# A graph layer on one core: the constant row of the one-hot comparison moves from SBUF to PSUM

## The chip, the core and the metric

The kernel runs on one core of one Trainium2 chip. Its engines are TensorE (PE: matmuls and transposes), VectorE (DVE), ScalarE (ACT), GpSimd (POOL, which here mainly issues indirect DMAs) and SyncE (SP, which issues plain DMAs). SBUF and PSUM are the two on-chip memories of 128 partitions; only matmuls, VectorE and ScalarE touch PSUM. The metric is the device time of one execution in microseconds (us), as the median of several runs.

## The reference, cut to what is computed

There are 6250 nodes with 256 features, and 100000 edges with a source and a destination node, sorted by destination.

```
neighbors  = x[dst]                                # 100000 x 256
h          = relu(neighbors @ fc_w + fc_b)
aggregated = max(segment_max(h, src, 6250), 0)
y          = x + concat([x, aggregated]) @ wm
out        = layernorm(y)                          # over the 256 features
```

## The kernel before, in words

**Products first.** Since `relu(x[dst] @ fc_w + fc_b)` depends only on the node, TensorE first computes `h` for every node (50 tiles of 125 nodes; transposes at L388, products at L406 and L407) and stores it to the table `h_rows` in HBM. TensorE may begin when POOL has added the identity to the weights (L351), written the constant row `iota` (L352, the numbers 0 to 127 along the free dimension, the same in each partition, bf16 in SBUF) and set `eps` (L353): all three stand behind one semaphore, `s_wcat`.

**Sort.** Meanwhile VectorE sorts the edges by source with a bitonic network (L697, L698: minimum and maximum of two halves). The last seven levels need transposes by TensorE, and ScalarE copies the results (L594 to L601). The sort's keys go to HBM and come back as `srt`, 782 rounds of 128 edges.

**The rounds.** One round is one gather and one step of a running maximum. POOL issues an indirect DMA (L364) that brings 128 rows of `h_rows` into a slot of `ring`, and VectorE computes `runmax = max(previous runmax * same_now, ring)` (L893) on 128x256 f32. Rounds go in halves of 17 (`HR`), 46 halves in all, and POOL runs one half ahead: it waits only for the staging of a half's neighbour numbers (`nbr_now`, L606, ScalarE, after VectorE has finished the half that used these slots before). The 17 gathers of a half signal in groups of 5, 5, 4 and 3. SP stores each finished group of `runmax` (L321).

**One-hots.** At the start of each half VectorE also builds two one-hot matrices for its 17 rounds: L868 compares `iota` (128 columns, repeated 17 times) with `node_p` (each value repeated 128 times) and writes `hot_p`, 128x2176 bf16; L870 does the same with 50 columns into `hot_i`, 128x850 bf16. TensorE multiplies them (L512) to count the edges of each node, between products of `x` with its weights (L492, evacuated by ScalarE at L615 into `base`). The order on VectorE is the order of the program: one-hots of a half, then its 17 steps. In the last half but one both remaining pairs of one-hots are built.

**Tail.** The counts tell which row of the running maximum ends each node. POOL gathers these rows (L382), TensorE transposes and multiplies them (L546, L555), VectorE adds the product in PSUM to `base` in SBUF (L937) and takes the statistics (L944), ScalarE normalises, SP stores.

**PSUM.** `tp`, `bp`, `xt_ps` and `mm_ps` take two banks each. The second bank of `bp` serves the sort's transposes, then one product of 128 columns (`wrow_ps`, L504), then nothing until the tail.

Of the kernel before, what the change touches and what calls it, by code (L numbers as in the profile page):

```python
# [21 lines left out]
BF16 = mybir.dt.bfloat16  # L22
I32 = mybir.dt.int32

P = 128
# [4 lines left out]
NT = NODES // NP  # L30
# [7 lines left out]
HALF = W // 2  # L38
# [7 lines left out]
HR = 17  # L46
# [17 lines left out]
C_ID, C_TRI, C_IOTA, C_SIGN, C_ROW, C_ONE = 0, P, 2 * P, 3 * P, 3 * P + 8, 4 * P  # L64
# [3 lines left out]
def build(nc, x, src, dst, fc_w, fc_b, wm, consts, out):  # L68
    assert NP * NT == NODES and AHEAD >= 2 and NP * EC == EDGES and 2 * HR * BODIES == ROUNDS and EC <= W
    ctx = ExitStack()  # L70
    with ctx:
        def sb(name, shape, dt):
            return ctx.enter_context(nc.sbuf_tensor(name, shape, dt))

        def ps(name, shape):
            return ctx.enter_context(nc.psum_tensor(name, shape, F32))

        def sem(name):
            return ctx.enter_context(nc.semaphore(name))
# [9 lines left out]
        cst = sb("cst", [P, C_ALL], F32)  # L89
# [12 lines left out]
        node_i = sb("node_i", [P, ROUNDS], BF16)  # L102
        nbr_now = sb("nbr_now", [P, 2, HR], I32)
        same_now = sb("same_now", [P, 2, HR], F32)
        iota = sb("iota", [P, P], BF16)
        hot_p = sb("hot_p", [P, 2, HR, P], BF16)
        hot_i = sb("hot_i", [P, 2, HR, NT], BF16)
        col = sb("col", [P, 16], F32)
# [36 lines left out]
        bp = ps("bp", [P, W])  # L145
# [4 lines left out]
        z_ps = bp[:, 0:D]  # L150
        wrow_ps = bp[:, HALF:HALF + P]
        carry_ps = xt_ps[:, 0, 0:D]

        y_ps = [mm_ps[:, 0, 0:D], mm_ps[:, 1, 0:D], bp[:, 0:D], bp[:, HALF:HALF + D], tp[:, 0:D]]

# [12 lines left out]
        s_wcat = sem("w_cat_ready")  # L168
# [25 lines left out]
        s_tab = [sem(f"table_stored_{h}") for h in range(2)]  # L194

        s_tab_end = [sem(f"last_group_stored_{h}") for h in range(2)]
        s_hot = sem("onehots_ready")
        s_hot_free = sem("onehots_free")
        s_cnt = sem("count_steps")
# [144 lines left out]
        @block.gpsimd  # L344
        def _(pool):

            pool.wait_ge(s_consts, 16)
            pool.wait_ge(s_weights, 64)
            for c in range(DC):
                diag = w_cat[:, c, D + c * P:D + (c + 1) * P]  # L350
                pool.tensor_tensor(diag, diag, ident, ALU.add)  # L351
            pool.tensor_copy(iota[:, :], cst[:, C_IOTA:C_IOTA + P])  # L352
            pool.memset(eps[:, :], EPS).then_inc(s_wcat, 1)  # L353

            for s in range(2):
                pool.wait_ge(s_h_st[s], 32 * (GROUPS // 2))
            with pool.Fori(0, BODIES) as i:
                for h in range(2):

                    pool.wait_ge(s_staged, 2 * i + h + 1)  # L360
                    pool.sem_inc(s_pool, 1)
                    for g, rounds in enumerate(GROUPS_OF_ROUNDS):
                        for r in rounds:
                            pool.indirect_dma_start(  # L364
                                ring[:, h * HR + r, :], None, h_dram,
                                bass.IndirectOffsetOnAxis(ap=nbr_now[:, h, r:r + 1], axis=0)).then_inc(s_rows[h][g], 16)


            for h in range(2):
                pool.wait_ge(s_tab[h], 16 + 16 * (len(GROUPS_OF_ROUNDS) - 1) * BODIES)  # L370
            pool.wait_ge(s_tab_end[0], 16 + 16 * BODIES)
            pool.indirect_dma_start(first_rows, None, table[0:FIX0, :],
                                    bass.IndirectOffsetOnAxis(ap=first_at[:, :], axis=0)).then_inc(s_first, 16)

            pool.wait_ge(s_tab_end[1], 16 + 16 * BODIES)
            pool.wait_ge(s_cnt, CNT_DONE)
            pool.wait_ge(s_fix_st, 16)
            for t in range(NT):
                if t >= 2 * HG:

                    pool.wait_ge(s_at, t - 2 * HG + 1)
                pool.indirect_dma_start(agg[t // HG % 2][:, t % HG, :], None, table,  # L382
                                        bass.IndirectOffsetOnAxis(ap=node_at[:, t:t + 1], axis=0)).then_inc(s_agg[t % (2 * HG)], 16)
# [193 lines left out]
        def _(act):  # L577
# [34 lines left out]
            def base_tile(n, slot):  # L612
                copy_turned(act, s_b_turned, s_b_copied, n, slot)
                act.wait_ge(s_b_mm, n + 1)
                act.copy(base[0:NP, bass.ds(n * D, D)], mm_ps[0:NP, slot, 0:D]).then_inc(s_base, 1)  # L615

            for n in range(2):
                base_tile(n, n)
            act.wait_ge(s_dec, 1)
# [55 lines left out]
        def _(dve):  # L675
# [183 lines left out]
                link(dve.tensor_tensor(node_at[:, :], last, t_b, ALU.add))  # L859


            dve.wait_ge(s_wcat, 1)
            dve.wait_ge(s_same, 2)
            def one_hots(i, h):
                t0 = 2 * HR * i + HR * h

                dve.wait_ge(s_hot_free, 2 * i + h + 1)
                dve.tensor_tensor(hot_p[:, h, :, :], iota[:, :].unsqueeze(1).to_broadcast([P, HR, P]),  # L868
                                  node_p[:, bass.ds(t0, HR)].unsqueeze(2).to_broadcast([P, HR, P]), ALU.is_equal)
                dve.tensor_tensor(hot_i[:, h, :, :], iota[:, 0:NT].unsqueeze(1).to_broadcast([P, HR, NT]),  # L870
                                  node_i[:, bass.ds(t0, HR)].unsqueeze(2).to_broadcast([P, HR, NT]),
                                  ALU.is_equal).then_inc(s_hot, 1)

            def half_of_rounds(i, h, last=False):
                t0 = 2 * HR * i + HR * h

                dve.wait_ge(s_tab[h], 16 * (len(GROUPS_OF_ROUNDS) - 1) * i + 16)
                dve.wait_ge(s_tab_end[h], 16 * i + 16)
                for g, rounds in enumerate(GROUPS_OF_ROUNDS):
                    if g == 0:  # L880
                        if last and h == 1:
                            node_rows()
                        else:
                            one_hots(i, h)
                            if last:

                                one_hots(i, 1)
                    dve.wait_ge(s_rows[h][g], 16 * len(rounds) * i + 16 * len(rounds))
                    for r in rounds:

                        dve.wait_ge(s_acc, t0 + r + 1)
                        slot = h * HR + r
                        dve.scalar_tensor_tensor(out=runmax[:, slot, :], in0=runmax[:, slot - 1 if slot else 2 * HR - 1, :],  # L893
                                                 scalar=same_now[:, h, r:r + 1], in1=ring[:, slot, :],
                                                 op0=ALU.mult, op1=ALU.max).then_inc(s_acc, 1)
# [113 lines left out]
```

## Time and profile before

| quantity | us |
|---|---|
| median of 3 runs | 1447.52 |
| lowest and highest run | 1447.5, 1450.52 |
| span of the profiled execution | 1442.4 |
| products and sort, until the first gather | 281 |
| the rounds (first gather to last) | 1074 |
| the rest | 88 |

The profile is of one execution. Its span runs from the first instruction to the last, and is 5.1 us below the median of the runs, which holds the launch as well. All sums are made against the span, and the 5.1 us are added at the end.

### The profile page before, as it was taken

What the parts mean: (1) busy time and instruction counts of PE and PEld (TensorE: products, weight loads), DVE (VectorE), ACT (ScalarE), POOL (GpSimd) and SP (SyncE); (2) the same over time, 40 slices, a digit from 0 to 9 for tenths busy, and PEclk for the clock granted to TensorE, in tenths of its full rate; (3) what the DMA queues carried; (4) which work ended last, traced back from release to release, by engine and by line L of the source; (5) the groups of instructions that cost most, each with busy time, mean ns of one, the idle gap of its engine ahead of it and who ended that gap; (6) DMA issues with size and microseconds to landing.
All of it is one profiled execution on the core that took longest, in us unless ns stands there. A gap on an engine that the chain in (4) does not pass through costs nothing. (4 is left out here: it accounts for less than half of the span.)

```text
span 1442.4 us, 10213 instructions
## 1 busy us (share of the span) xinstructions
PE 436.4 (30%) x1903; PEld 269.3 (19%) x1903; DVE 798.8 (55%) x1639; ACT 156.2 (11%) x450; POOL 885.6 (61%) x841
## 2 busy tenths in 40 slices
PE   4998756521111212121211112121211111120296
PEld 2554433310010101010100101010101001010175
DVE  6913999855454545545454545455454545455465
ACT  1222222100000000000000000000000000000056
POOL 0000000177777777777777777777777777777574
PEclk9999555555555555555555555555555555555599
DMA  3222110256566565656565665656565655655556
GB/s 89 71 71 72 36 36 18 75 180 206 186 200 200 195 205 188 203 191 205 184 203 183 206 199 189 208 194 200 194 204 183 204 196 190 202 191 195 169 159 190
DMA packets 79707, 240.50 MB, mean 167 GB/s; under 512 B 17822, under 2 KB 24971, under 8 KB 79691
## 3 DMA queue, kind: packets, MB, share of 16 engines
q0 software_dynamic: 39984, 109.24, 26.4%
q1 hardware_dynamic: 39706, 131.09, 25.2%
q14 instruction: 12, 0.09, 0.0%
q8 instruction: 5, 0.08, 0.0%
HBM read 124.30 MB, written 115.95 MB: 167 GB/s over the span
## 5 line engine op out<-in xcount | busy, mean ns | idle before, releaser
L364 POOL DMA_INDIRECT ring<-h_rows,nbr_now x782 | 835.1, 1068 | 500.0 <-ACT nbr_now L606 262.1
L893 DVE SCALAR_TENSOR_TENSOR runmax<-runmax,same_now,ring 128x256 f32<-128x256 f32 x782 | 381.0, 487 | 523.0 <-DMA ring<-h_rows,nbr_now 501.6
L512 PE MATMUL tp<-hot_i,hot_p 128*128 128x50 bf16 x782 | 40.9, 218 | 820.0 <-DVE hot_i L870 820.0
L512 PEld LDWEIGHTS tp<-hot_i,hot_p 128*128 128x128 bf16 x782 | 34.8, 119 | 852.2 <-DVE hot_i L870 852.2
L868 DVE TENSOR_TENSOR hot_p<-iota,node_p 128x2176 bf16<-128x2176 bf16 x46 | 111.4, 2422 | 4.9 <-issue 4.3
L492 PE MATMUL mm_ps<-w_cat,xt 128*125 128x256 f32 x200 | 103.5, 671 | 23.0 <-ACT xt L417 23.0
L697 DVE TENSOR_TENSOR ring<-ring 128x256 f32<-128x256 f32 (+5 forms) x238 | 105.1, 442 | 3.5
L698 DVE TENSOR_TENSOR ring<-ring 128x256 f32<-128x256 f32 (+5 forms) x238 | 104.5, 439 | 0.0
L406 PE MATMUL mm_ps<-w_cat,xt 128*125 128x256 f32 x200 | 93.9, 620 | 0.6
L417 ACT COPY xt<-xt_ps 128x250 f32<-128x250 f32 x150 | 55.3, 369 | 349.6 <-PE xt_ps L388 300.3
L606 ACT COPY nbr_now<-nbr 128x17 int32 (+1 forms) x46 | 9.4, 207 | 643.2 <-DVE runmax L893 643.2
L492 PEld LDWEIGHTS mm_ps<-w_cat,xt 128*125 128x125 f32 x200 | 57.8, 320 | 52.0 <-ACT xt L417 42.5
L406 PEld LDWEIGHTS mm_ps<-w_cat,xt 128*125 128x125 f32 x200 | 55.8, 309 | 21.8 <-issue 7.5
L382 POOL DMA_INDIRECT ring<-running_max,node_at x50 | 47.3, 946 | 20.3 <-issue 11.3
L407 PE MATMUL mm_ps<-bias,cst 1*125 1x256 f32 x100 | 55.9, 656 | 0.0
L870 DVE TENSOR_TENSOR hot_i<-iota,node_i 128x850 bf16<-128x850 bf16 x46 | 47.6, 1036 | 0.0
L388 PE MATMUL xt_ps<-cst,x_again 125*128 125x125 f32 x100 | 33.6, 439 | 34.0 <-DMA x_again<-in_x 28.0
L697 DVE TENSOR_TENSOR ring<-tp,ring 128x256 f32<-128x256 f32 (+1 forms) x15 | 6.1, 406 | 53.7 <-ACT ring L598 53.7
L388 PE MATMUL xt_ps<-cst,runmax 125*128 125x125 f32 x100 | 29.4, 423 | 19.5 <-POOL eps L353 19.5
L432 ACT ACTIVATE runmax<-mm_ps 125x256 f32<-125x256 f32 x50 | 19.2, 384 | 122.6 <-PE mm_ps L407 122.6
L615 ACT COPY base<-mm_ps 125x256 f32 (+1 forms) x50 | 18.6, 373 | 112.1 <-PE mm_ps L492 112.1
L407 PEld LDWEIGHTS mm_ps<-bias,cst 1*125 1x125 f32 x100 | 22.7, 282 | 30.5 <-issue 30.5
(109 smaller groups left out, 364.0 us busy)
## 6 DMA issues: line engine op xcount, KB each, us to landing
running_max<-runmax SPq DMA_DIRECT2D x92, 640.0 KB
running_max<-runmax SPq DMA_DIRECT2D x46, 512.0 KB
running_max<-runmax SPq DMA_DIRECT2D x46, 384.0 KB, 3.1
ring<-h_rows,nbr_now POOLq DMA_INDIRECT x782, 2.9
x_again<-in_x SPq DMA_DIRECT2D x50, 125.0 KB
runmax<-in_x SPq DMA_DIRECT2D x10, 560.0 KB
h_rows<-runmax SPq DMA_DIRECT2D x10, 560.0 KB
out_y<-base SPq DMA_DIRECT2D x10, 560.0 KB
```

Source lines behind the costliest of these rows:

```text
L364: pool.indirect_dma_start(ring[:, h * HR + r, :], None, h_dram, bass.IndirectOffsetOnAxis(ap=nbr_now[:, h, r:r + 1], axis=0)).then_inc(s_r ...
L388: ins = pe.transpose(xt_ps[:, slot, c * P:c * P + NP], rows[0:NP, c * P:(c + 1) * P], ident[0:NP, 0:NP])
L406: pe.matmul(mm_ps[0:NP, slot, 0:D], xt[:, slot, c, 0:NP], w_cat[:, c, 0:D], start=(c == 0), stop=False)
L407: pe.matmul(mm_ps[0:NP, slot, 0:D], ones[0:1, 0:NP], bias[0:1, :], start=False, stop=True).then_inc(s_mm, 1)
L417: act.copy(xt[:, slot, :, 0:NP], xt_ps[:, slot, 0:D].rearrange("p (c n) -> p c n", c=DC)[:, :, 0:NP]).then_inc(copied, 1)
L492: ins = pe.matmul(mm_ps[0:NP, slot, 0:D], xt[:, slot, c, 0:NP], w_cat[:, c, D:2 * D], start=(c == 0), stop=(c == DC - 1))
L512: ins = pe.matmul(cnt_ps, hot_p[:, h, r, :], hot_i[:, h, r, :], start=False, stop=False, skip_group_check=True)
L697: dve.tensor_tensor(out_low, low, high, ALU.min)
L698: return dve.tensor_tensor(out_high, low, high, ALU.max)
L868: dve.tensor_tensor(hot_p[:, h, :, :], iota[:, :].unsqueeze(1).to_broadcast([P, HR, P]), node_p[:, bass.ds(t0, HR)].unsqueeze(2).to_broadc ...
L870: dve.tensor_tensor(hot_i[:, h, :, :], iota[:, 0:NT].unsqueeze(1).to_broadcast([P, HR, NT]), node_i[:, bass.ds(t0, HR)].unsqueeze(2).to_br ...
L893: dve.scalar_tensor_tensor(out=runmax[:, slot, :], in0=runmax[:, slot - 1 if slot else 2 * HR - 1, :], scalar=same_now[:, h, r:r + 1], in1 ...
```

## The change

`iota` in SBUF is dropped, and the same 128 numbers lie in PSUM, in 128 columns of `bp`'s second bank, as f32 (`iota_ps`). POOL no longer writes the row; ScalarE copies it from the constants in SBUF, after the last tile of `h` and ahead of the first tile of `base`, with a semaphore of its own, for which VectorE waits once ahead of the rounds. The two comparisons read their first operand from PSUM; their second operand, their outputs and their shapes stay. Nothing else is changed.

```diff
-        iota = sb("iota", [P, P], BF16)
...
+        iota_ps = bp[:, HALF + P:HALF + 2 * P]
...
+        s_iota = sem("iota_in_psum")
...
-            pool.tensor_copy(iota[:, :], cst[:, C_IOTA:C_IOTA + P])
             pool.memset(eps[:, :], EPS).then_inc(s_wcat, 1)
...
+            act.copy(iota_ps, cst[:, C_IOTA:C_IOTA + P]).then_inc(s_iota, 1)
             for n in range(2):
                 base_tile(n, n)
...
-            dve.wait_ge(s_wcat, 1)
+            dve.wait_ge(s_iota, 1)
             dve.wait_ge(s_same, 2)
...
-                dve.tensor_tensor(hot_p[:, h, :, :], iota[:, :].unsqueeze(1).to_broadcast([P, HR, P]),
+                dve.tensor_tensor(hot_p[:, h, :, :], iota_ps.unsqueeze(1).to_broadcast([P, HR, P]),
                                   node_p[:, bass.ds(t0, HR)].unsqueeze(2).to_broadcast([P, HR, P]), ALU.is_equal)
-                dve.tensor_tensor(hot_i[:, h, :, :], iota[:, 0:NT].unsqueeze(1).to_broadcast([P, HR, NT]),
+                dve.tensor_tensor(hot_i[:, h, :, :], iota_ps[:, 0:NT].unsqueeze(1).to_broadcast([P, HR, NT]),
                                   node_i[:, bass.ds(t0, HR)].unsqueeze(2).to_broadcast([P, HR, NT]),
                                   ALU.is_equal).then_inc(s_hot, 1)
```

The instructions of ScalarE where the products of `h` end and those of `base` begin, in the kernel before (L432 is the evacuation of `h`, L417 the copy of transposed tiles, L615 the evacuation of `base`):

```order
L417 COPY xt<-xt_ps 128x2x125 [waits x_transposed] x2
L432 ACTIVATE runmax<-mm_ps 125x256 [waits h_product_done] x2
L417 COPY xt<-xt_ps 128x2x125 [waits base_x_transposed]
L615 COPY base<-mm_ps 125x256 [waits base_product_done]
L417 COPY xt<-xt_ps 128x2x125 [waits base_x_transposed]
```

The same place on ScalarE in the changed kernel:

```order
L417 COPY xt<-xt_ps 128x2x125 [waits x_transposed] x2
L432 ACTIVATE runmax<-mm_ps 125x256 [waits h_product_done] x2
L617 COPY bp<-cst 128x128
L417 COPY xt<-xt_ps 128x2x125 [waits base_x_transposed]
L615 COPY base<-mm_ps 125x256 [waits base_product_done]
```

One copy of 128x128, which waits for nothing, has come in between the last evacuation of `h` and the first transposed tile of `base`. On POOL one instruction, the cast at L352, is gone from between the weights and `eps`; all other engines issue the same instructions in the same order.

## Rows read from the trace of the kernel before

**Rows 1.** The page: busy us (share) xinstructions; moved GB/s in 40 slices.

```profile
PE 436.4 (30%) x1903; PEld 269.3 (19%) x1903; DVE 798.8 (55%) x1639; ACT 156.2 (11%) x450; POOL 885.6 (61%) x841
...
GB/s 89 71 71 72 36 36 18 75 180 206 186 200 200 195 205 188 203 191 205 184 203 183 206 199 189 208 194 200 194 204 183 204 196 190 202 191 195 169 159 190
```

**Rows 2.** Stretches: length, then PE, PEld, DVE, ACT, POOL busy, clock, DMA share, GB/s.

```profile
40.00:100.00 60.00, 59.87 (x137) 33.51 (x136) 36.33 (x82) 12.84 (x34) 0.00 (x0) 1.00 0.27 78
...
281.00:1355.00 1074.00, 173.44 (x1075) 105.17 (x1075) 544.90 (x914) 49.68 (x186) 835.11 (x782) 0.50 0.60 196
```

**Rows 3.** The chain that ended last, end of the rounds: start us, us, what.

```profile
1352.16 0.95 POOL ring L364
...
1353.41 3.38 DMA ring<-h_rows,nbr_now
```

**Rows 4.** The page, costliest groups: busy, mean ns of one, idle before and its end.

```profile
L364 POOL DMA_INDIRECT ring<-h_rows,nbr_now x782 | 835.1, 1068 | 500.0 <-ACT nbr_now L606 262.1
L893 DVE SCALAR_TENSOR_TENSOR runmax<-runmax,same_now,ring 128x256 f32<-128x256 f32 x782 | 381.0, 487 | 523.0 <-DMA ring<-h_rows,nbr_now 501.6
...
L868 DVE TENSOR_TENSOR hot_p<-iota,node_p 128x2176 bf16<-128x2176 bf16 x46 | 111.4, 2422 | 4.9 <-issue 4.3
```

**Rows 5.** Line L364 alone: ns min/median/max of one; idle us, times, until what.

```profile
L364 POOL DMA_INDIRECT ring<-h_rows,nbr_now x782: 942/946/3183, 281.5 to 1353.4; - x196
...
  issue: 237.9, 781
```

**Rows 6.** Instructions in order of time around one comparison: start us, us, instruction.

```profile
608.10 0.94 POOL L364 DMA_INDIRECT ring<-h_rows,nbr_now  x1 [0.30 <-issue]
...
609.98 1.52 DVE L893 SCALAR_TENSOR_TENSOR runmax<-runmax,same_now,ring 128x256 f32<-128x256 f32 x3 [2.06 <-DMA ring<-h_rows,nbr_now]
610.60 1.19 POOL L364 DMA_INDIRECT ring<-h_rows,nbr_now  x1 [0.30 <-issue]
...
611.71 2.42 DVE L868 TENSOR_TENSOR hot_p<-iota,node_p 128x2176 bf16<-128x2176 bf16 x1 [0.21 <-issue]
...
612.10 2.85 POOL L364 DMA_INDIRECT ring<-h_rows,nbr_now  x1 [0.30 <-issue]
...
614.05 1.04 DVE L870 TENSOR_TENSOR hot_i<-iota,node_i 128x850 bf16<-128x850 bf16 x1
...
615.25 0.94 POOL L364 DMA_INDIRECT ring<-h_rows,nbr_now  x1 [0.30 <-issue]
...
618.07 2.56 DVE L893 SCALAR_TENSOR_TENSOR runmax<-runmax,same_now,ring 128x256 f32<-128x256 f32 x5 [2.98 <-DMA ring<-h_rows,nbr_now]
```

**Rows 7.** The first and the last of the gathers that overlap L868, in order of time.

```profile
292.72 2.03 POOL L364 DMA_INDIRECT ring<-h_rows,nbr_now  x1 [0.30 <-issue]
...
1314.63 2.98 POOL L364 DMA_INDIRECT ring<-h_rows,nbr_now  x1 [0.31 <-issue]
```

**Rows 8.** The tail's gathers (L382), as rows 5; then two instructions in order of time.

```profile
L382 POOL DMA_INDIRECT ring<-running_max,node_at x50: 942/947/957, 1364.9 to 1426.2; - x50
...
1373.54 0.42 DVE L937 TENSOR_TENSOR base<-mm_ps,base 125x256 f32<-125x256 f32 x1 [1.64 <-PE mm_ps L555]
1373.66 0.95 POOL L382 DMA_INDIRECT ring<-running_max,node_at  x1 [0.30 <-issue]
```

**Rows 9.** In order of time: the cast, TensorE's start, VectorE's long wait in the sort.

```profile
18.75 0.63 POOL L352 CAST iota<-cst 128x128 bf16<-128x128 f32 x1
...
19.47 0.71 PEld L388 LDWEIGHTS xt_ps<-cst,runmax 125*128 125x128 f32 x4 [19.47 <-POOL eps L353]
...
129.02 0.42 DVE L697 TENSOR_TENSOR ring<-tp,ring 128x256 f32<-128x256 f32 x1 [51.77 <-ACT ring L598]
```

**Rows 10.** ScalarE in order of time, where the new copy comes.

```profile
274.64 0.37 ACT L417 COPY xt<-xt_ps 128x250 f32<-128x250 f32 x1 [5.62 <-PE xt_ps L388]
```

**Rows 11.** Groups by shape: VectorE with both inputs in SBUF, and with one in PSUM.

```profile
L697 DVE TENSOR_TENSOR ring<-ring 128x256 f32<-128x256 f32 x173 | 72.2, 417 | 1.7
...
L697 DVE TENSOR_TENSOR ring<-tp,ring 128x256 f32<-128x256 f32 x13 | 5.5, 424 | 52.5 <-ACT ring L598 52.5
```

## The prediction

> **What bounds the kernel now.** I read the busy times first [rows 1]: no engine is busy for more than 61% of the span, so an average tells nothing and the stages have to be read apart. The stretches [rows 2] show one stage of 1074 of the 1442.4 us, the rounds, and in it POOL is busy for 835.1 us with 782 gathers. The question is whether its other 239 us are waits. They are not: the line of the gathers has 237.9 us of idle time in 781 pieces of 0.30 us, all put down to "issue", and apart from the wait for the very first gather there is no other [rows 4, 5]. POOL therefore never waits for data, slots or VectorE; it issues a gather every 0.946 + 0.304 = 1.25 us, and the stage lasts as long as 782 of these take. The chain of waits says the same: it goes back along the gathers from the last one, whose landing (3.38 us) the end of the rounds waits for [rows 3]. VectorE, the other candidate, idles for 501.6 us in this stage until gathered rows land [rows 4]. So only what makes a gather shorter or longer on POOL moves the end.
>
> Then the spread of one gather: median 946 ns, minimum 942, maximum 3183, mean 1068 [rows 4, 5]. Something stretches a few of them. The instructions in order of time show what [rows 6]: while VectorE runs L868 (611.71 to 614.13), the gather that starts at 612.10 takes 2.85 us and ends at 614.95, 0.82 us after L868 ends. An undisturbed gather needs 0.946 us, so this one did some 0.13 us of its work, stood until L868 was over, and did the rest. I followed this over the whole stage: each of the 46 executions of L868 holds back exactly one gather, and in all 46 the gather ends 0.81 to 0.82 us after L868. The first and the last of them are in [rows 7]; the 46 last between 2.03 and 3.18 us, 121.6 us together. L893 does the same on a smaller scale: 107 gathers are stretched by at most 0.26 us, such as the 1.19 us at 610.60, beside the second of three back-to-back L893 [rows 6]. Both L868 and L893 take two tensors from SBUF.
>
> **Does an operand in PSUM end that?** The tail has the test. L937 there adds a tensor in PSUM to one in SBUF, operands in the order in which the changed L868 would have them, while POOL issues the 50 gathers of L382. All of these take 942 to 957 ns [rows 8]. Most overlaps say little, since a gather that comes first isn't held. But seven gathers start while an L937 has been running for over 0.1 us and has 0.15 us or more still to go. The gather at 1373.66 in [rows 8] is one: L937 ends at 1373.96, and under a hold as by L868 the gather would end 0.82 us later, at 1374.78, with a length of 1.12. It took 0.95, and the other six 944 to 949 ns. So a VectorE instruction with one input in PSUM and one in SBUF doesn't hold a gather.
>
> The Trainium skill has two rules on this, both in "SBUF — State Buffer", section "Who interferes with whom". One is that a VectorE instruction with at most one SBUF input, outside the two-port modes, doesn't contend with GpSimd; the seven gathers agree. The other speaks against the change: a two-input instruction with both tensors in SBUF takes only the read side of the shared ports, and descriptor generation, by an inference the page marks as such, needs the write side, so that a `tensor_tensor` would not stall such a DMA. By that rule the long gathers would have another cause and the change would bring nothing, the first rival below; the 46 of 46 gathers that end with L868 speak against it.
>
> **The change part by part.**
> - The comparison L868 no longer holds a gather. The other 736 gathers last 835.1 − 121.6 = 713.5 us, 0.970 each, small holds by L893 included. I let the 46 become like them: 46 × 0.970 = 44.6, which saves 121.6 − 44.6 = **77.0 us**, all on the path. At 0.946 each, without new holds by L893, it would be 78.1.
> - L870 takes no time from POOL now, since L868 releases POOL 0.82 + 0.30 us before the next gather starts, and L870 is over by then [rows 6]. It would hold one in L868's place if it stayed in SBUF; it moves too, so nothing is added.
> - The comparisons themselves. An input in PSUM costs VectorE 424 against 417 ns for 256 columns [rows 11]: 7 ns an instruction if it is a fixed price, 1.7% if it goes by the column. That is 92 × 7 ns = 0.6 us in all, or 1.7% of 46 × (2.42 + 1.04) = 2.7 us. It is hidden: VectorE waits 2.98 us for rows after L870 [rows 6]. When POOL is faster that wait shrinks by the 1.9 us which the gather lost, to some 1.1 us, and stays a wait; if it were gone, VectorE would merely start its steps later, and POOL, a half ahead, would not see it.
> - The cast on POOL, 0.63 us, goes. TensorE's first instruction waits for what follows it [rows 9], TensorE is then busy without a break [rows 2], and VectorE's sort waits 51.77 us for that work until 129.02 [rows 9]. So the cast is on the path: −0.6 us, and between −0.63 and nothing if a load comes late. The sort, the last products and the first gather move up together.
> - The new copy on ScalarE: 128 columns. The nearest row, 250 columns, takes 0.37 us [rows 10]. It falls into ScalarE's idle 5.62 us ahead of L417 and costs nothing; without that cover it would cost at most 0.37. What it writes is ready some 20 us before VectorE needs it, so the new wait isn't one.
> - What is late next. Without the 46 holds, a half takes 17 × 1.275 = 21.7 us on POOL against 1074/46 = 23.35 now. VectorE's work in one is 17 × 0.487 + 2.42 + 1.04, with gaps about 12.5 us. POOL stays the bound.
>
> Sum: 77.0 + 0.6 = 77.6 us off the span, 1364.8. With the 5.1 us between span and median, **1369.9 us**.
>
> **The rivals.**
> 1. *The hold stays*, because it hangs on the second operand, which still comes from SBUF, or on something in L868 other than its ports (its repeated operands, its bf16 output), of which the tail's L937 has none. Then only the cast goes: 1447.5 − 0.6 = 1446.9. The seven gathers of the tail speak against the first form; nothing in the trace excludes the second, except that L893, which has neither, holds gathers as well. 5%.
> 2. *Transfers become the bound.* The rounds move 196 GB/s × 1074 us = 210.5 MB [rows 2]; in 997 us that is 211 GB/s, while the highest slice of the page has 208 [rows 1]. If 208 were all there is, the stage would take 1012 us, saving 62: 1447.5 − 62 − 0.6 = 1384.9. Against it: DMA engines are busy for 0.60 of the stage, and stretches of several gathers at the full 1.25 us stand between any two holds. 6%.
> 3. *More small holds by L893.* Those of before cost 736 × (0.970 − 0.946) = 17 us. Their number hangs on where landings fall in the 1.25 us rhythm, which was broken once in a half and now isn't. None would give 1353, twice as many 1387. I take half of that either way as usual, ±9, and give what lies beyond on the slow side 6%.
> 4. *Slower: VectorE becomes the bound* because comparing f32 from PSUM with bf16 from SBUF is slow. It decides the time where 17 steps with their gaps (8.9 us) and the pair of comparisons (3.4 us now) exceed POOL's 21.7 us, at 3.8 times the present price, and the kernel is slower than before from 23.35, at 4.3 times. At five times a half takes 25.8 us: 46 × 2.45 = 113 us more, 1560. The rows with PSUM inputs say 1.02 times [rows 11]. 3%.
>
> **How the numbers follow.** The forecast, 1361 to 1379 by the small holds, has 80%; beyond it on the slow side lie rivals 2 and 3 (12%, 1379 to 1398), then rival 1 (5%) and rival 4 (3%). The range takes in the transfers' 1385: 1360 to 1386, with some 88%. A measurement of this kernel can tell about 0.2% from no change; faster by more than that has 0.92, within it 0.05 (rival 1), slower 0.03.
>
> **What would show it.** Right: the gathers' longest near 1.2 us and their mean 0.97; 46 comparisons within 2% of 2.42 and 1.04 us; POOL's idle time still all "issue"; the rounds some 997 us long; the first gather 0.6 us earlier. Wrong: gathers of 2 to 3 us beside the comparisons (rival 1); new waits of POOL for L606, or landings that lengthen (rival 2); a mean gather over 1.0 us without long ones (rival 3); VectorE's waits for rows gone (rival 4).

## The result and the profile after

The changed kernel takes 1367.06 us as the median of four runs (1366.53 to 1368.3), the kernel before 1448.1 beside it. The ratio is 0.9438, with a 95% interval of 0.9425 to 0.9452. The forecast was 1369.9 us, 1360 to 1386. The profiled span went from 1442.4 to 1363.6 us, 78.8 less.

The rounds of the changed kernel, as [rows 2] (length, then PE, PEld, DVE, ACT, POOL busy, granted clock, DMA share, GB/s):

```profile
281.00:1277.00 996.00, 173.27 (x1075) 104.95 (x1075) 544.57 (x913) 49.64 (x186) 757.00 (x781) 0.50 0.65 211
```

The stretch is 996 us where it was 1074. VectorE and TensorE did the same work in it; POOL's busy time fell. The groups of instructions on the page say where (line, operation, count, busy us, mean ns of one, idle before), as [rows 4]; line numbers of VectorE's part are one higher than before:

```profile
L364 POOL DMA_INDIRECT ring<-h_rows,nbr_now x782 | 758.5, 970 | 498.4 <-ACT nbr_now L606 260.3
L894 DVE SCALAR_TENSOR_TENSOR runmax<-runmax,same_now,ring 128x256 f32<-128x256 f32 x782 | 381.5, 488 | 444.2 <-DMA ring<-h_rows,nbr_now 422.6
...
L869 DVE TENSOR_TENSOR hot_p<-bp,node_p 128x2176 bf16<-128x2176 f32 x46 | 111.4, 2421 | 4.9 <-issue 4.3
...
L871 DVE TENSOR_TENSOR hot_i<-bp,node_i 128x850 bf16<-128x850 f32 x46 | 47.5, 1032 | 0.0
```

The gathers last 758.5 us instead of 835.1, the mean fell from 1068 to 970 ns, and the comparisons themselves cost VectorE what they did, 2421 and 1032 ns. Nearly all that was gained comes from these gathers, which the change doesn't touch. The line of the gathers alone (minimum, median, maximum; idle time), as [rows 5]:

```profile
L364 POOL DMA_INDIRECT ring<-h_rows,nbr_now x782: 945/949/1265, 279.2 to 1274.8; - x196
...
  issue: 238.1, 781
```

No gather lasts over 1.27 us, against 3.18 before, and POOL still never waits for anything after its first gather. Around one comparison, in order of time, as [rows 6]:

```profile
606.60 1.52 DVE L894 SCALAR_TENSOR_TENSOR runmax<-runmax,same_now,ring 128x256 f32<-128x256 f32 x3 [1.16 <-DMA ring<-h_rows,nbr_now]
...
608.04 2.42 DVE L869 TENSOR_TENSOR hot_p<-bp,node_p 128x2176 bf16<-128x2176 f32 x1
...
608.74 0.95 POOL L364 DMA_INDIRECT ring<-h_rows,nbr_now  x1 [0.30 <-issue]
...
610.00 0.95 POOL L364 DMA_INDIRECT ring<-h_rows,nbr_now  x1 [0.30 <-issue]
610.38 1.03 DVE L871 TENSOR_TENSOR hot_i<-bp,node_i 128x850 bf16<-128x850 f32 x1
611.25 0.95 POOL L364 DMA_INDIRECT ring<-h_rows,nbr_now  x1 [0.31 <-issue]
...
614.09 2.63 DVE L894 SCALAR_TENSOR_TENSOR runmax<-runmax,same_now,ring 128x256 f32<-128x256 f32 x5 [2.68 <-DMA ring<-h_rows,nbr_now]
```

Two gathers (608.74 and 610.00) start while L869 runs, and a third while L871 does; each takes 0.95 us. In [rows 6] the gather in that place took 2.85.

**Where the 78.8 us are.** The gathers give 835.1 − 758.5 = 76.6; their pauses cost 0.2 more (238.1 against 237.9). The first gather starts 2.3 us earlier, at 279.2 instead of 281.5. What follows the last gather is as long as before (87.9 us in both).

### The profile page after: what moved, and what is told of

It is laid out like the page before. It is cut to its first block and busy times, and to the rows that moved or that the text cites. A ratio compares the mean times of both kernels' runs of the same rounds, so it can differ in the third digit from the quotient of the medians.

```text
span 1363.6 us, 10213 instructions
## 1 busy us (share of the span) xinstructions
PE 437.2 (32%) x1903; PEld 269.0 (20%) x1903; DVE 799.0 (59%) x1639; ACT 156.5 (11%) x451; POOL 808.3 (59%) x840
## 5 line engine op out<-in xcount | busy, mean ns | idle before, releaser
L364 POOL DMA_INDIRECT ring<-h_rows,nbr_now x782 | 758.5, 970 | 498.4 <-ACT nbr_now L606 260.3
L894 DVE SCALAR_TENSOR_TENSOR runmax<-runmax,same_now,ring 128x256 f32<-128x256 f32 x782 | 381.5, 488 | 444.2 <-DMA ring<-h_rows,nbr_now 422.6
L869 DVE TENSOR_TENSOR hot_p<-bp,node_p 128x2176 bf16<-128x2176 f32 x46 | 111.4, 2421 | 4.9 <-issue 4.3
L417 ACT COPY xt<-xt_ps 128x250 f32<-128x250 f32 x150 | 55.3, 369 | 371.8 <-PE xt_ps L388 324.0
L382 POOL DMA_INDIRECT ring<-running_max,node_at x50 | 47.4, 948 | 19.7 <-issue 10.4
L871 DVE TENSOR_TENSOR hot_i<-bp,node_i 128x850 bf16<-128x850 f32 x46 | 47.5, 1032 | 0.0
L432 ACT ACTIVATE runmax<-mm_ps 125x256 f32<-125x256 f32 x50 | 19.2, 385 | 123.6 <-PE mm_ps L407 123.6
L615 ACT COPY base<-mm_ps 125x256 f32 (+1 forms) x50 | 18.6, 373 | 111.9 <-PE mm_ps L492 111.9
```

What stands on the lines that cost most here:

```text
L364: pool.indirect_dma_start(ring[:, h * HR + r, :], None, h_dram, bass.IndirectOffsetOnAxis(ap=nbr_now[:, h, r:r + 1], axis=0)).then_inc(s_r ...
L417: act.copy(xt[:, slot, :, 0:NP], xt_ps[:, slot, 0:D].rearrange("p (c n) -> p c n", c=DC)[:, :, 0:NP]).then_inc(copied, 1)
L869: dve.tensor_tensor(hot_p[:, h, :, :], iota_ps.unsqueeze(1).to_broadcast([P, HR, P]), node_p[:, bass.ds(t0, HR)].unsqueeze(2).to_broadcast ...
L871: dve.tensor_tensor(hot_i[:, h, :, :], iota_ps[:, 0:NT].unsqueeze(1).to_broadcast([P, HR, NT]), node_i[:, bass.ds(t0, HR)].unsqueeze(2).to ...
```

## Experiments

All kernels were timed beside the kernel before, and their ratios are against it.

### The row in SBUF again, written by ScalarE

```diff
-            act.copy(iota_ps, cst[:, C_IOTA:C_IOTA + P]).then_inc(s_iota, 1)
+            act.copy(iota[:, :], cst[:, C_IOTA:C_IOTA + P]).then_inc(s_iota, 1)   # iota: SBUF, bf16
...                                            # both comparisons read iota
```

> The changed kernel with one thing put back: the constant row lies in SBUF again, in bf16, but ScalarE writes it, as it writes the row in PSUM, and the cast on POOL stays away. Theory (a VectorE instruction with two tensors in SBUF holds a gather until it ends, and the row in PSUM ends that): 46 gathers of 2.0 to 3.2 us are back, mean gather 1.07 us, 1445 to 1449 us. Rival (the gain came from what else the change did: POOL without its cast, another start, another rhythm): 1365 to 1370 us and no gather over 1.3 us.

Measured: 1447.19 us, ratio 0.9998 (0.9985 to 1.0012). The group of the gathers on this kernel's page:

```profile
L365 POOL DMA_INDIRECT ring<-h_rows,nbr_now x782 | 832.9, 1065 | 498.2 <-ACT nbr_now L607 260.3
```

Their shortest, median and longest, by line:

```profile
L365 POOL DMA_INDIRECT ring<-h_rows,nbr_now x782: 942/946/3177, 279.8 to 1349.5; - x196
```

46 gathers of 2.02 to 3.18 us are back, each beside a large comparison. This kernel has everything of the change but the row's place and, with it, its type (bf16 instead of f32); the next kernel tells these two apart. It also tells that taking the cast away from POOL is worth nothing that can be measured.

### The same with an f32 row in SBUF

```diff
+        iota = sb("iota", [P, P], F32)        # as above, but f32
```

> The row in SBUF, but in f32, the type that it has in PSUM. Separates the place from the type. Theory (the place decides): as with the bf16 row in SBUF, 1443 to 1449 us and 46 gathers over 2 us. Rival (the f32 operand, read in another way than bf16, decides): 1365 to 1370 us.

Measured: 1448.58 us, ratio 1.0009 (0.9998 to 1.002). The line of the gathers:

```profile
L365 POOL DMA_INDIRECT ring<-h_rows,nbr_now x782: 942/949/3182, 279.7 to 1359.5; - x196
```

All 46 long gathers are there again (2.51 to 3.18 us). The type, which the change alters along with the place, does nothing that can be measured, so the place is the cause.

### One comparison at a time

```diff
-                dve.tensor_tensor(hot_i[:, h, :, :], iota_ps[:, 0:NT].unsqueeze(1)...
+                dve.tensor_tensor(hot_i[:, h, :, :], iota[:, 0:NT].unsqueeze(1)...      # large in PSUM, small in SBUF
```

> Only the large comparison (2176 columns) reads the row in PSUM; the small one (850 columns) reads a row in SBUF. Theory: the small one, 1.03 us long, now holds gathers by itself. Laid over the gathers of the changed kernel's trace it would catch one in most halves, by up to 0.74 us, 10 us in all: 1373 to 1382 us, with gathers of up to 1.7 us. Rival (only the long instruction matters, or the hold has to do with the first of the pair): 1365 to 1370 us.

Measured: 1386.77 us, ratio 0.9579 (0.9563 to 0.9595): more than any theory said. The gathers of this kernel on the page:

```profile
L365 POOL DMA_INDIRECT ring<-h_rows,nbr_now x782 | 780.0, 997 | 500.3 <-ACT nbr_now L607 262.2
```

One of them in order of time, with the comparison that holds it:

```profile
465.22 1.03 DVE L873 TENSOR_TENSOR hot_i<-iota,node_i 128x850 bf16<-128x850 bf16 x1
465.45 1.62 POOL L365 DMA_INDIRECT ring<-h_rows,nbr_now  x1 [0.30 <-issue]
```

The small comparison ends at 466.25 and the gather at 467.07, 0.82 us later: the pattern of the large one. 44 gathers are held so, for 17.8 us together (at most 0.87 each), where I had put 10. The estimate had laid the small comparison over the gathers of a kernel without these holds; but a hold shifts all that follows, and in the shifted rhythm more of the gathers were caught, and for longer. The mechanism stands, the way of estimating it doesn't. The reverse:

```diff
-                dve.tensor_tensor(hot_p[:, h, :, :], iota_ps.unsqueeze(1)...
+                dve.tensor_tensor(hot_p[:, h, :, :], iota[:, :].unsqueeze(1)...         # large in SBUF, small in PSUM
```

> Only the small comparison (850 columns) reads the row in PSUM; the large one (2176 columns) reads a row in SBUF. Theory: the large one holds one gather in each half as before, and the small one never did, since the released gather ends with it: 1443 to 1449 us. Rival (the two share the 77 us): some 1400 us or in between.

Measured: 1446.72 us, ratio 0.9991 (0.9981 to 1.0), 46 gathers over 2 us. So before the change the small comparison cost nothing, as it ran in the shadow of the large one's hold, and by itself it costs a quarter of that. The two parts don't add up: moving only the small one brings nothing, moving only the large one brings three quarters, and moving both brings all.

### The other operand in PSUM

```diff
-  dve.tensor_tensor(hot_p[...], iota_ps..., node_p..., ALU.is_equal)
+  dve.tensor_tensor(hot_p[...], node_p..., iota_ps..., ALU.is_equal)      # and the same for hot_i
```

> The changed kernel with the operands of both comparisons in the other order: the node numbers in SBUF first, the row in PSUM second. Theory (one tensor in SBUF is too few for a hold, whichever operand it is): 1364 to 1371 us, no gather over 1.3 us. Rival (the second operand's place alone decides): also without holds here, but the changed kernel itself, whose second operand is in SBUF, would have had them, so only a return of the holds, 1440 to 1449 us, would say that the first operand's place decides.

Measured: 1364.55 us, ratio 0.9443 (0.9412 to 0.9474), like the changed kernel. No gather stands beside a comparison for longer; the one long one of this kernel, 1.44 us, is the third of all, at 283.08, while VectorE still decodes the sorted keys:

```profile
L364 POOL DMA_INDIRECT ring<-h_rows,nbr_now x782: 942/946/1442, 280.4 to 1273.3; - x196
```

Which of the two operands is in PSUM doesn't matter; that one of them is, does.

### The large comparison twice

```diff
+  dve.tensor_tensor(hot_x[:, h, :, :], iota_ps..., node_p..., ALU.is_equal)   # hot_x is read by nobody
   dve.tensor_tensor(hot_p[:, h, :, :], iota_ps..., node_p..., ALU.is_equal)
```

> The changed kernel with the large comparison done twice in each half, the first time into a buffer that nobody reads; both read the row in PSUM. It adds 46 x 2.34 = 108 us of work to VectorE. Theory: VectorE has room (it waits 422.6 us for gathered rows in the rounds), POOL isn't held and doesn't wait for VectorE: 1364 to 1371 us, with VectorE's wait for rows near 320 us. Rival (VectorE is near its limit, and a comparison that were twice as slow would already show): 1400 to 1475 us.

Measured: 1366.16 us, ratio 0.9455 (0.9427 to 0.9483). VectorE did 106 us more (904.9 against 799.0 us busy), and its wait for gathered rows shrank by as much, from 422.6 to 317.3 us:

```profile
L897 DVE SCALAR_TENSOR_TENSOR runmax<-runmax,same_now,ring 128x256 f32<-128x256 f32 x782 | 381.1, 487 | 339.3 <-DMA ring<-h_rows,nbr_now 317.3
```

With the row in SBUF the same doubling:

```diff
+  dve.tensor_tensor(hot_x[:, h, :, :], iota..., node_p..., ALU.is_equal)
   dve.tensor_tensor(hot_p[:, h, :, :], iota..., node_p..., ALU.is_equal)
```

> The same doubling with the row in SBUF, written by ScalarE. Theory: the gather that the first comparison holds is released when that ends, and 1.1 us later the next gather runs into the second one, which still has 1.2 us to go: a second hold of some 1.1 us in each half, 50 us more than with one comparison in SBUF: 1490 to 1502 us. Rival (each half pays one hold whatever VectorE does): 1445 to 1449 us.

Measured: 1495.41 us, ratio 1.0336 (1.0296 to 1.0377). One pair of comparisons and the gathers that they hold:

```profile
652.66 2.42 DVE L871 TENSOR_TENSOR hot_x<-iota,node_p 128x2176 bf16<-128x2176 bf16 x1
...
653.34 2.56 POOL L366 DMA_INDIRECT ring<-h_rows,nbr_now  x1 [0.30 <-issue]
...
654.99 2.42 DVE L873 TENSOR_TENSOR hot_p<-iota,node_p 128x2176 bf16<-128x2176 bf16 x1
...
656.20 2.03 POOL L366 DMA_INDIRECT ring<-h_rows,nbr_now  x1 [0.30 <-issue]
```

The first gather ends at 655.90, 0.82 us after the first comparison (655.08), the next at 658.23, 0.82 us after the second (657.41). The second hold costs 49.9 us over the 46 halves, the first 81.1. The same 106 us of VectorE's work are free with one operand in PSUM and cost 48 us (1495.4 against 1447.2; 49 by the ratios, as the two were timed apart) with both in SBUF. It is not VectorE's load that counts, but whether its instructions take both tensors from SBUF while POOL has gathers to issue.

### The steps of the running maximum from PSUM, too

What remained in the changed kernel were 124 gathers stretched by at most 0.32 us, 17.3 us together; 119 of them (16.7 us) end 0.82 us after a step (L894), which reads `runmax` and `ring` from SBUF. In this kernel ScalarE, idle for most of the rounds, copies each gathered slot into one of two PSUM banks that are free there, and VectorE reads it from PSUM. The output is computed as before.

```diff
+        step_ps = [tp[:, HALF:HALF + D], bp[:, 0:D]]
+        off_ps = bp[:, HALF + 2 * P:HALF + 2 * P + 1]                  # makes room in tp
...
+            def rows_to_psum(i, h, g):                                  # ScalarE
+                rounds = GROUPS_OF_ROUNDS[g]
+                act.wait_ge(s_rows[h][g], 16 * len(rounds) * i + 16 * len(rounds))
+                for r in rounds:
+                    if h == 1 or r > 1:
+                        act.wait_ge(s_acc, 2 * HR * i + HR * h + r)     # the bank's last reader is done
+                    act.copy(step_ps[(h + r) % 2], ring[:, h * HR + r, :]).then_inc(s_step, 1)
...
-                    dve.wait_ge(s_rows[h][g], 16 * len(rounds) * i + 16 * len(rounds))
+                        dve.wait_ge(s_step, t0 + r + 1)                 # for each step
...
-                                                 scalar=same_now[:, h, r:r + 1], in1=ring[:, slot, :],
+                                                 scalar=same_now[:, h, r:r + 1], in1=step_ps[(h + r) % 2],
```

> The changed kernel, in which the steps of the running maximum, too, have one operand in PSUM: ScalarE copies each gathered slot of 128x256 from SBUF into one of two PSUM banks in turn, and VectorE reads it there. What is computed stays the same. Theory: the 124 gathers that were still stretched, 17.3 us together, were held by these steps, which had two tensors in SBUF; now no gather is stretched: longest under 1.0 us, mean 0.949, some 1350 us (1347 to 1353). ScalarE's 782 copies (0.37 us each) and VectorE's longer chain fit into a half of 21.3 us. Rival 1 (the small stretches are POOL's own): 1366 to 1369 us. Rival 2 (the added hand-over from ScalarE to VectorE becomes the bound): above 1370 us, with POOL waiting for L606.

Measured: 1349.47 us, ratio 0.934 (0.9319 to 0.9361), below the changed kernel's 0.9438 with intervals that don't meet. Two of the costliest groups on its page:

```profile
L366 POOL DMA_INDIRECT ring<-h_rows,nbr_now x782 | 740.2, 947 | 498.3 <-ACT nbr_now L608 260.4
L912 DVE SCALAR_TENSOR_TENSOR runmax<-runmax,same_now,bp 128x256 f32<-128x256 f32 x391 | 187.6, 480 | 218.6 <-ACT bp L636 187.3
```

The gathers by line:

```profile
L366 POOL DMA_INDIRECT ring<-h_rows,nbr_now x782: 942/946/1272, 280.0 to 1257.2; - x196
...
  issue: 238.0, 781
```

The mean gather is 947 ns. Six of the 782 are still stretched, 0.7 us together, four of them among the first six, while VectorE decodes the sorted keys; the longest, 1.27 us, is one of these, where under 1.0 was expected. So the small stretches were holds by the steps, rival 1 falls; and POOL still waits for nothing, rival 2 falls as well. Two steps and their copies in order of time:

```profile
609.46 0.95 POOL L366 DMA_INDIRECT ring<-h_rows,nbr_now  x1 [0.30 <-issue]
609.71 0.38 ACT L636 COPY bp<-ring 128x256 f32<-128x256 f32 x1 [0.24 <-DVE runmax L912]
609.78 0.48 DVE L912 SCALAR_TENSOR_TENSOR runmax<-runmax,same_now,tp 128x256 f32<-128x256 f32 x1
610.29 0.38 ACT L636 COPY tp<-ring 128x256 f32<-128x256 f32 x1 [0.21 <-DVE runmax L912]
610.36 0.48 DVE L912 SCALAR_TENSOR_TENSOR runmax<-runmax,same_now,bp 128x256 f32<-128x256 f32 x1
```

ScalarE fills one bank while VectorE reads the other; a step comes every 0.58 us, about 0.06 us later than back-to-back steps before, and the gather beside them takes its 0.95. The rounds' 978 us are now 782 x 1.25: nothing is left to take away but the gathers.

### The staging of the first neighbour numbers

```diff
-            for n in range(2):
-                base_tile(n, n)
+            base_tile(0, 0)
             act.wait_ge(s_dec, 1)
             for h in range(2):
                 stage_neighbours(h, h * HR).then_inc(s_staged, 1)
-            for n in range(2, AHEAD):
+            for n in range(1, AHEAD):
```

> The changed kernel with ScalarE staging the neighbour numbers for the first gathers ahead of the second tile of base, not behind it. In the profile of before, the first gather came 2.3 us later than in that of after, of which the cast is 0.6; the other 1.7 went with two products of h that ran at a higher granted clock, and ScalarE's second tile of base ended ahead of the staging in both. Theory (ScalarE's order at that place gates the first gather when the clock is low): the first gather starts within 1.3 us of VectorE's decoding at L799 whatever the clock, and the median is 0 to 2 us lower: 1365 to 1367 us. Rival (the start is gated elsewhere): no change, 1366 to 1368 us.

Measured: 1365.11 us, ratio 0.9451 (0.943 to 0.9473); the changed kernel has 0.9438 (0.9425 to 0.9452). On top of the steps from PSUM:

> The same with ScalarE staging the first neighbour numbers ahead of the second tile of base. Theory: 0 to 2 us below the kernel with the steps in PSUM alone, 1347 to 1352 us. Rival: no different from it.

Measured: 1349.23 us, ratio 0.9332 (0.9316 to 0.9349), against 0.934 without it. Neither differs from its partner by what can be measured. The traces do show the order at work. ScalarE in the last of these kernels, in order of time:

```profile
277.47 0.37 ACT L617 COPY base<-mm_ps 125x256 f32<-125x256 f32 x1 [2.16 <-PE mm_ps L494]
278.79 0.31 ACT L608 COPY nbr_now<-nbr 128x17 int32<-128x17 int32 x2 [0.94 <-DVE nbr L816]
279.00 0.36 ACT L419 COPY xt<-xt_ps 128x250 f32<-128x250 f32 x1
```

The first tile of `base` is done at 277.84; TensorE's granted clock was 0.50 in 262 to 268 us, as in the profile of before. A second tile ahead of the staging takes some 2.95 us in such a rhythm (277.17 to 280.11 in the kernel before), so by this estimate the staging would have come at 280.8 and not 278.79. That is 2 us of 1349 in executions in which TensorE runs late there. In the profile of the first of these two kernels the clock was 0.78 there, and its first gather, at 279.82, is no earlier than those of the kernels with the old order in such executions (279.2 to 280.4): by time the order shows nothing, by the rows of one execution it does.

## Why the prediction was right

**The bound.** POOL's issue of gathers set the length of the rounds, and it still does. The stage's DMA share rose to 0.65 and its rate to 211 GB/s, as reckoned, with no new wait, and the median gather lands after 3.0 us, against 2.9 before: rival 2 (transfers) fell. VectorE's waits for rows shrank to 422.6 us and stayed waits.

**The hold.** Rival 1 said that the hold might hang on the second operand or on something else in the comparison. The swapped operands, the f32 row and the row in SBUF leave one reading for the comparisons, and the copies into PSUM say the same of the steps: with both tensors in SBUF they hold a gather, with one of the two in PSUM they don't. The seven gathers of the tail in [rows 8] had said so before.

That is no rule for every instruction with a single tensor in SBUF. While VectorE decodes the sorted keys, ahead of the rounds' steps, instructions with one tensor in SBUF and none in PSUM hold gathers, too, in the changed kernel as well:

```profile
279.17 1.21 POOL L364 DMA_INDIRECT ring<-h_rows,nbr_now  x1 [260.35 <-ACT nbr_now L606]
279.69 0.57 DVE L801 TENSOR_SCALAR seg<-srt 128x783 int32<-128x783 int32 x1 [1.65 <-DMA srt<-sorted_keys]
280.29 0.55 DVE L802 TENSOR_SCALAR nbr<-srt 128x748 int32<-128x748 int32 x1
280.68 0.98 POOL L364 DMA_INDIRECT ring<-h_rows,nbr_now  x1 [0.30 <-issue]
```

The second gather ends at 281.66, 0.82 us after L802 (280.84), like one beside a comparison in SBUF. The first had started half a microsecond ahead of L801 and still ends at 280.38, 0.12 us after it (280.26), so it was held late in its work; in six other kernels the first gather does the same. The holds during the decoding cost the changed kernel 0.7 us in all, but they show that an operand in PSUM, and not merely one tensor fewer in SBUF, is what was tested here.

Of the two rules of the Trainium skill that were weighed ("SBUF — State Buffer", section "Who interferes with whom"), the traces agree with the first (at most one SBUF input, outside the two-port modes, doesn't contend) for the comparisons and steps with an operand in PSUM; whether L801 and L802 ran in such a mode, no run here shows. The second has a two-input instruction block only GpSimd's reads and infers that descriptor generation goes on. What it infers, that such a DMA isn't stalled, doesn't hold for these indirect DMAs: the doubled comparison in SBUF stopped 92 gathers, two in each half. Whether it is the reading of the row numbers or the writing of descriptors that stands still, no run here shows.

**The size.** The term of the sum was 77.0 us, and the gathers gave 76.6. The choice between 0.970 and 0.946 us for the 46 released gathers was a guess that the small holds would stay what they were: those by the steps went from 107 (16.2 us) to 119 (16.7 us), and the new mean is 970 ns. That the term fits to 0.4 us is partly luck, since what the 46 holds cost differs from execution to execution: 78.1 us above undisturbed gathers in the profile of before, but 79.7, 86.8 and 87.3 in the three kernels that have one large comparison in SBUF (row in SBUF, row in f32, only the small one in PSUM).

**The cast, a term that came out by chance.** It was put at −0.6 us, with the first gather 0.6 us earlier. TensorE did start earlier, and the sort with it:

```profile
18.73 0.09 POOL L353 MEMSET eps<- 128x1 f32 x1
...
18.88 0.47 PE L388 MATMUL xt_ps<-cst,runmax 125*128 125x125 f32 x1 [18.88 <-POOL eps L353]
...
128.43 0.42 DVE L698 TENSOR_TENSOR ring<-tp,ring 128x256 f32<-128x256 f32 x1 [50.65 <-ACT ring L598]
```

18.88 against 19.47, and 128.43 against 129.02 [rows 9]: 0.59 us. But in the other ten kernels, none of which has the cast, TensorE starts between 19.00 and 19.64, on either side of the 19.47 of before, and the kernel with the row in SBUF, which lacks the cast too, is no faster. The step was right in its chain and blind to the scatter of that start, which is as large as the term.

**The first gather, a term that was missed.** It came 2.3 us earlier, not 0.6. ScalarE stages its neighbour numbers behind the second tile of `base`, and that tile waits for the last products of `h`. In the profile of before the stretch 262 to 268 us has TensorE at the lower of its two levels:

```profile
262.00:268.00 6.00, 5.96 (x13) 3.29 (x12) 6.00 (x19) 0.95 (x3) 0.00 (x0) 0.50 0.00 0
```

In that of after the clock rose to the higher level for part of it, while the engine did the same transposes and products:

```profile
262.00:268.00 6.00, 4.01 (x12) 2.12 (x12) 6.00 (x19) 1.02 (x4) 0.00 (x0) 0.78 0.13 40
```

So the staging followed the decoded keys at once, at 278.07, where before it had waited for the tile until 280.38. In two of the ten other profiles (the large comparison from PSUM and the doubled one in SBUF) it came late again (281.5 and 282.0), with the clock at 0.50 in that stretch, so this is scatter between executions and not the change; what moves the clock there, no run shows. My reading of that place was that the new copy would be covered and all else would move together; that the last step into the first gather was a tile of `base`, not the sort, I had not looked for.

**What stands around the span.** 5.1 us were added for the launch; the median of after is 3.5 us above the profiled span. The runs whose own span is on record lie 1.9 to 3.1 us above it, so at least 2.0 of the 5.1 were not the launch: the profiled execution of before was shorter than its median run. Of the 2.8 us by which the forecast was too high, 1.2 are in the span (1.7 for the first gather, less 0.6 in the rounds), and 1.6 are this.

**Rivals 3 and 4.** The small holds changed by 0.5 us, well inside the ±9. The comparison from PSUM costs 2421 ns against 2422, and even twice of it is free: VectorE was far from the point at which it would have made the kernel slower.

## What to carry to other kernels

When an engine that issues indirect DMAs is the bound, look at the spread of one issue, not at its mean, and lay the long ones beside what VectorE does at that moment: an end that keeps a fixed distance to the end of another engine's instruction points to a hold, and moving one operand tests it. A small constant operand, read in each long instruction, is a cheap one to move to PSUM, and ScalarE can bring larger ones there while it idles. Removing one of two overlapping causes can bring nothing (the small comparison) or most of it (the large one, three quarters); try them together and each alone.

## What the runs showed of the hardware

- In the rounds, a gather issued by POOL that starts when a VectorE instruction with two SBUF tensors has run for 0.1 us or more ends 0.81 to 0.84 us after that instruction, whatever its length (0.49, 1.03 and 2.42 us were seen) and whether its operands are bf16 or f32; undisturbed it takes 0.946. Beside an instruction with one tensor in PSUM and one in SBUF it takes 0.946 as well.
- VectorE loses little in return: the steps take 487 ns with both tensors in SBUF (472 to 555) and 480 with one in PSUM (470 to 483), the large comparison up to 2461 before and up to 2425 after. None of the 620 steps of before that start while a gather is running takes over 486 ns.
- With all comparisons and steps reading one operand from PSUM, 776 of 782 gathers were undisturbed, at 1.25 us each, while the 16 DMA engines were busy for 0.66 of the stage at 214 GB/s.
- ScalarE's copy of 128x256 f32 from SBUF to PSUM takes 0.375 us, and with two banks in turn it feeds VectorE at one step in 0.58 us.
